# Selecting table weights by bit planes: groups of four chunks, two leaf buffers, an unpadded inner dimension, other places for the chunks

## The edit

- The inner dimension is 688 and no longer padded to 768, so a chunk has 268 columns for 288. The last of its tiles has 48 rows.
- Indices are loaded and masks made for four chunks at a time (1072 columns), in two buffers: group 0 in `start`, groups 1 and 2 at pairs 0 and 3 of layer 0's heads, group 3 in `between`. The separate int32 tile of bit 0 is gone: leaves read the byte plane.
- There are two leaf buffers. Leaf 0 is written straight into the weights, and the predicated copies end there (five for each chunk, where there were three), so ScalarE copies nothing. The zeroing of padding is gone.
- Chunks 0 and 1 have their leaves in `start` (1 is selected at the head of layer 0's heads), 2 to 8 lie in layer 0's heads at pairs 0 to 6, 9 to 11 in the experts, 12 and 13 in `between`, 14 and 15 in layer 1's heads at pairs 0 and 1.

```diff
@@ -40,8 +40,8 @@
 Q_RANK1, QK1, NOPE1, VD1 = 192, 192, 128, 128
 EXPERTS = 8
 ROUTED = 7
-INTER, INTER_PAD = 688, 768
-IT = INTER_PAD // P
+INTER = 688
+IT = -(-INTER // P)
 LUT = 16
 NEG = -1e30
 BIG = 3e38
@@ -53,15 +53,15 @@
 PLAIN = ({"rope": 128, "key": 256}, {"rope": 256})
 
 
-LUT_COLS = 2 * DC * INTER_PAD + IT * D
+LUT_COLS = 2 * DC * INTER + IT * D
 LUT_CHUNKS = 16
 LUT_CHUNK = LUT_COLS // LUT_CHUNKS
+LUT_GROUP = 4 * LUT_CHUNK
 LUT_HALF = LUT // 2
 LUT_BITS = 4
-FIRST_LEVEL, LATER_LEVELS = range(1, 2), range(2, LUT_BITS)
 WORD = 4
 
-LUT_START, LUT_HEADS0, LUT_EXPERTS, LUT_BETWEEN, LUT_HEADS1 = 0, range(1, 6), range(6, 9), 9, range(10, 16)
+LUT_START, LUT_HEADS0, LUT_EXPERTS, LUT_BETWEEN, LUT_HEADS1 = range(0, 2), range(2, 9), range(9, 12), range(12, 14), range(14, 16)
 HALVES = 2
 
 
...
+            "index": keep("lut_index", [P, 2, LUT_GROUP], I32), "bits": keep("lut_bits", [P, 2, LUT_BITS, LUT_GROUP], U8),
             "table": keep("lut_table", [P, LUT]), "steps": keep("lut_steps", [P, LUT_HALF]),
-            "bit0": keep("lut_bit0", [P, LUT_CHUNK], I32), "leaf": keep("lut_leaf", [P, LUT_HALF, LUT_CHUNK]),
-            "zero": keep("zero", [P, 1]),
+            "leaf": keep("lut_leaf", [P, 2, LUT_HALF, LUT_CHUNK]),
             "LW": keep("lut_weights", [P, LUT_COLS]),
         }
-        lut = top.named("table_loaded index_loaded0 index_loaded1 steps_done bits_done leaves_done level_done zeroed made")
+        lut = top.named("table_loaded index_loaded0 index_loaded1 steps_done bits_done leaves_done level_done made")
         g.update(shared_memory(nc, w, top))
         ahead = top.sem("loaded_ahead")
         stored = top.sem("stored")
...
@@ -273,59 +272,60 @@
     return slice(chunk * LUT_CHUNK, (chunk + 1) * LUT_CHUNK)
 
 
-def load_index(eng, a, g, lut, chunk):
-    eng.dma_start(g["index"][:, chunk % 2, :], a["index"][chunk]).then_inc((lut.index_loaded0, lut.index_loaded1)[chunk % 2], 16)
-
-
-def lut_prepare(nc, dve, g, lut, chunk):
-
-    index, bits = g["index"][:, chunk % 2, :], g["bits"]
-    words = bits[:].bitcast(I32)
-    dve.wait_ge((lut.index_loaded0, lut.index_loaded1)[chunk % 2], 16 * (chunk // 2 + 1))
+def load_index(eng, a, g, lut, group):
+    eng.dma_start(g["index"][:, group % 2, :], a["index"][group]).then_inc((lut.index_loaded0, lut.index_loaded1)[group % 2], 16)
+
+
+def lut_bits(g, bit, chunk):
+
+    group, part = divmod(chunk, 4)
+    return g["bits"][:, group % 2, bit, part * LUT_CHUNK:(part + 1) * LUT_CHUNK]
+
+
+def lut_prepare(nc, dve, g, lut, group):
+
+    index, bits = g["index"][:, group % 2, :], g["bits"][:, group % 2]
+    words = bits.bitcast(I32)
+    dve.wait_ge((lut.index_loaded0, lut.index_loaded1)[group % 2], 16 * (group // 2 + 1))
     nc.vector.tensor_copy(bits[:, 0, :], index).then_inc(lut.bits_done, 1)
-    nc.vector.tensor_scalar(g["bit0"][:], index, 1, None, ALU.bitwise_and).then_inc(lut.bits_done, 1)
-    dve.wait_ge(lut.bits_done, 6 * chunk + 1)
+    dve.wait_ge(lut.bits_done, 5 * group + 1)
     for bit in (1, 2, 3, 0):
         if bit == 0:
-            dve.wait_ge(lut.bits_done, 6 * chunk + 5)
-        every = sum((1 << bit if bit else LUT) << (8 * i) for i in range(WORD))
+            dve.wait_ge(lut.bits_done, 5 * group + 4)
+        every = sum(1 << (bit + 8 * i) for i in range(WORD))
         nc.vector.tensor_scalar(words[:, bit, :], words[:, 0, :], every, None, ALU.bitwise_and).then_inc(lut.bits_done, 1)
 
 
 def lut_leaves(nc, pool, g, lut, chunk):
 
     pool.wait_ge(lut.steps_done, 1)
-    pool.wait_ge(lut.bits_done, 6 * chunk + 2)
-    wait(pool, lut.made, chunk)
+    pool.wait_ge(lut.bits_done, 5 * (chunk // 4 + 1))
+    wait(pool, lut.made, chunk - 1)
     for i in range(LUT_HALF):
-        nc.gpsimd.tensor_scalar(g["leaf"][:, i, :], g["bit0"][:], g["steps"][:, i:i + 1], g["table"][:, 2 * i:2 * i + 1],
+        out = g["leaf"][:, chunk % 2, i, :] if i else g["LW"][:, lut_columns(chunk)]
+        nc.gpsimd.tensor_scalar(out, lut_bits(g, 0, chunk), g["steps"][:, i:i + 1], g["table"][:, 2 * i:2 * i + 1],
                                 ALU.mult, ALU.add).then_inc(lut.leaves_done, 1)
 
 
-def lut_select(nc, dve, g, lut, chunk, levels=range(1, LUT_BITS)):
-
-    leaf, bits = g["leaf"], g["bits"]
+def lut_select_first(nc, dve, g, lut, chunk):
+
+    leaf, made = g["leaf"][:, chunk % 2], g["LW"][:, lut_columns(chunk)]
     dve.wait_ge(lut.leaves_done, LUT_HALF * (chunk + 1))
-    dve.wait_ge(lut.bits_done, 6 * (chunk + 1))
-    for level in levels:
-        pairs, gap = LUT_HALF >> level, 1 << (level - 1)
-        at = leaf[:].rearrange("p (n two) c -> p n two c", n=pairs)
-        mask = bits[:, level, :].unsqueeze(1).to_broadcast([P, pairs, LUT_CHUNK])
-        wait(dve, lut.level_done, 3 * chunk + level - 1)
-        nc.vector.copy_predicated(at[:, :, 0, :], mask, at[:, :, gap, :]).then_inc(lut.level_done, 1)
-    if chunk == LUT_CHUNKS - 1 and LUT_BITS - 1 in levels:
-
-        dve.wait_ge(lut.level_done, 3 * LUT_CHUNKS)
-        nc.vector.copy_predicated(leaf[:, 0, LUT_CHUNK - D:], bits[:, 0, LUT_CHUNK - D:], g["zero"][:].to_broadcast([P, D])).then_inc(lut.zeroed, 1)
-
-
-def lut_keep(nc, act, a, g, lut, chunk):
-    act.wait_ge(lut.level_done, 3 * (chunk + 1))
-    if chunk == LUT_CHUNKS - 1:
-        act.wait_ge(lut.zeroed, 1)
-    nc.scalar.activation(g["LW"][:, lut_columns(chunk)], g["leaf"][:, 0, :], ACT.Copy).then_inc(lut.made, 1)
-    if chunk + 2 < LUT_CHUNKS:
-        load_index(act, a, g, lut, chunk + 2)
+    pairs = leaf.rearrange("p (n two) c -> p n two c", two=2)[:, 1:]
+    mask = lut_bits(g, 1, chunk)
+    nc.vector.copy_predicated(pairs[:, :, 0, :], mask.unsqueeze(1).to_broadcast([P, LUT_HALF // 2 - 1, LUT_CHUNK]), pairs[:, :, 1, :]
+                              ).then_inc(lut.level_done, 1)
+    nc.vector.copy_predicated(made, mask, leaf[:, 1, :]).then_inc(lut.level_done, 1)
+
+
+def lut_select_last(nc, dve, g, lut, chunk):
+
+    leaf, made = g["leaf"][:, chunk % 2], g["LW"][:, lut_columns(chunk)]
+    dve.wait_ge(lut.level_done, 4 * chunk + 2)
+    nc.vector.copy_predicated(leaf[:, 4, :], lut_bits(g, 2, chunk), leaf[:, 6, :]).then_inc(lut.level_done, 1)
+    nc.vector.copy_predicated(made, lut_bits(g, 2, chunk), leaf[:, 2, :]).then_inc(lut.level_done, 1)
+    dve.wait_ge(lut.level_done, 4 * chunk + 4)
+    nc.vector.copy_predicated(made, lut_bits(g, 3, chunk), leaf[:, 4, :]).then_inc(lut.made, 1)
 
 
 
...
             nc.gpsimd.affine_select(out=g["mask_b"][:], in_=g["mask_b"][:], compare_op=ALU.is_ge, fill=NEG, base=0,
                                     pattern=[[-1, P]], channel_multiplier=1).then_inc(s.const_made, 1)
-            lut_leaves(nc, pool, g, lut, LUT_START)
+            for chunk in LUT_START:
+                lut_leaves(nc, pool, g, lut, chunk)
 
         @block.tensor
...
@@ -587,13 +586,14 @@
             dve.wait_ge(lut.table_loaded, 16)
             pairs = g["table"][:].rearrange("p (n two) -> p n two", two=2)
             nc.vector.tensor_tensor(g["steps"][:], pairs[:, :, 1], pairs[:, :, 0], ALU.subtract).then_inc(lut.steps_done, 1)
-            lut_prepare(nc, dve, g, lut, LUT_START)
+            lut_prepare(nc, dve, g, lut, 0)
             for h in range(HALVES):
                 norm.vector_normalise(nc, dve, h)
             for h in range(HALVES):
                 norm.vector_low(nc, dve, h)
             folds.vector(nc, dve, 0, 0)
-            lut_select(nc, dve, g, lut, LUT_START)
+            lut_select_first(nc, dve, g, lut, LUT_START[0])
+            lut_select_last(nc, dve, g, lut, LUT_START[0])
             dve.wait_ge(s.k_ready, HALVES)
             nc.vector.tensor_copy(KV[:], k_ps).then_inc(s.kv_ready, 1)
             dve.wait_ge(s.q_hi, 1)
...
@@ -690,7 +690,7 @@
     at = offsets(PLAIN[layer])
 
 
-    chunk_of = {p: c for p, c in zip(range(2 - layer, PAIRS - 1), (LUT_HEADS0, LUT_HEADS1)[layer])}
+    chunk_of = dict(enumerate((LUT_HEADS0, LUT_HEADS1)[layer]))
     with Stage(nc, f"{w.name}_hd{layer}") as k:
         starts = [sum(SEES[:i]) for i in range(TILES + 1)]
 
@@ -756,6 +756,9 @@
                     stage_fold(sp, a, g, staged, p)
                     wait(sp, folds.sem.plain_lo_done, p - 3)
                     stage_plain(sp, a, g, staged, p)
+                    if p in (FOLDED + 2, FOLDED + 3):
+                        sp.wait_ge(lut.bits_done, 5 * (p - FOLDED - 2) + 1)
+                        load_index(sp, a, g, lut, p - FOLDED)
                 for e in range(2):
                     for n in ("up", "gate"):
                         load_expert(sp, a, moe, n, e)
@@ -937,8 +940,6 @@
                 if h >= 2:
                     for i in range(TILES):
                         copy_turned(h - 2, i)
-                if e == 1 and p - 1 in chunk_of:
-                    lut_keep(nc, act, a, g, lut, chunk_of[p - 1])
                 for i in range(EARLY, TILES):
                     exps(h, i)
                 if h == 3 and layer == 0:
...
@@ -990,6 +991,9 @@
```

(66 more changed lines are left out.)

## The program it belongs to

```python
def _ghost_linear(x, idx, lut):          # idx: int32 indices 0..15, lut: 16 floats
    w = lut[idx]
    return jnp.einsum('bsh,oh->bso', x, w)
gate = _ghost_linear(x, gate_idx, lut)   # x has 256 columns, INTER = 688
up = _ghost_linear(x, up_idx, lut)
h = jax.nn.silu(gate) * up
return _ghost_linear(h, down_idx, lut)
```

## Baseline

| | |
|---|---|
| median of 3 runs | 423.27 us (422.87 to 423.52) |
| the profiled execution | 421.89 us; span of its slowest core 420.1 us |
| spans of the cores that own the last tile | 400.4 to 403.3 us |
| spans of the cores that own the first three tiles | 413.4 to 420.1 us |
| busy: PE, DVE, ACT, POOL | 328.2, 224.4, 186.2, 200.4 us |
| leaves on POOL | 128 instructions, 78.6 us, 628 ns each |
| predicated copies on DVE | 48 instructions, 56.1 us |

### Profiler output for the unedited kernel

How to read it: one execution, slowest core, us unless ns; L and a number is a source line. 1 busy time by engine, 2 the same in 40 slices (tenths; PEclk the granted TensorE clock), 3 DMA queues, 4 the chain that set the end, 5 groups by cost and what they waited for, 6 DMA issues and landing times. The chain is left out here.

```text
span 420.1 us, 5634 instructions; the slowest of 8 cores (400.4 to 420.1 us)
## 1 busy us (share of the span) xinstructions
PE 328.2 (78%) x1695; PEld 241.0 (57%) x1695; DVE 224.4 (53%) x522; ACT 186.2 (44%) x508; POOL 200.4 (48%) x237
## 2 busy tenths in 40 slices
PE   1724876979878899888695697877798888868996
PEld 1613555647556577787695576534555555545553
DVE  0542665575767633889899431421466667741112
ACT  1530255544645555756363332421556566643100
POOL 1415541797679802897984120202486777700000
PEclk9975787996898899999886856966999999989999
DMA  2603102214000033448181034000000000000001
GB/s 53 211 14 125 45 19 64 65 44 134 16 2 16 25 131 101 147 159 255 47 232 50 0 125 140 0 1 0 2 0 16 15 16 15 2 1 2 0 0 38
DMA packets 14422, 24.43 MB, mean 58 GB/s; under 512 B 2464, under 2 KB 9008, under 8 KB 14384
## 3 DMA queue, kind: packets, MB, share of 16 engines
q1 hardware_dynamic: 12368, 21.93, 16.7%
q10 hardware_dynamic: 2016, 2.07, 1.7%
HBM read 23.58 MB, written 0.41 MB: 57 GB/s over the span
## 5 line engine op out<-in xcount | busy, mean ns | idle before, releaser
L301 POOL TENSOR_SCALAR first_all_lut_leaf<-first_all_lut_bit,first_all_lut_steps,first_all_lut_table 128x288 f32<-128x288 int32 x128 | 78.6, 628 | 47.4 <-DVE first_all_lut_bits L292 30.5
L908 ACT ACTIVATE first_hd_probs<-first_hd_s_ps,first_hd_negmax 128x128 f32<-128x128 f32 (+2 forms) x96 | 44.9, 471 | 66.3 <-DVE first_hd_negmax L979 65.8
L315 DVE COPY_PREDICATED first_all_lut_leaf<-first_all_lut_bits,first_all_lut_leaf 128x1152 f32<-128x1152 uint8 (+2 forms) x48 | 56.1, 1168 | 7.0 <-POOL first_all_lut_leaf L301 6.3
L819 PE MATMUL first_hd_t_ps<-first_all_identity,first_hd_probs 128*128 128x128 f32 x192 | 36.5, 289 | 26.8 <-ACT first_hd_probsT L915 13.6
L979 DVE TENSOR_REDUCE first_hd_negmax<-first_hd_s_ps 128x1 f32<-128x128 f32 (+2 forms) x96 | 36.5, 415 | 32.6 <-PE first_hd_s_ps L811 32.4
L819 PEld LDWEIGHTS first_hd_t_ps<-first_all_identity,first_hd_probs 128*128 128x128 f32 x192 | 22.1, 144 | 42.5 <-issue 23.6
L1040 POOL TENSOR_TENSOR first_hd_RS<-first_hd_RS,first_at0i_sin 128x384 f32<-128x384 f32 x16 | 18.0, 1122 | 33.4 <-DVE first_hd_RS L974 32.4
L915 ACT ACTIVATE first_hd_probsT<-first_hd_t_ps 128x128 f32<-128x128 f32 (+2 forms) x48 | 17.3, 388 | 20.6 <-PE first_hd_t_ps L819 20.5
L810 PE MATMUL first_hd_s_ps<-first_at0i_KE,first_hd_QE 128*128 128x128 f32 (+2 forms) x48 | 18.2, 488 | 9.9 <-POOL first_at0i_KO L1045 5.4
L915 ACT ACTIVATE first_probsT<-first_hd_t_ps 128x128 f32<-128x128 f32 (+2 forms) x48 | 17.0, 384 | 15.6 <-PE first_hd_t_ps L819 15.6
L811 PE MATMUL first_hd_s_ps<-first_all_causal_mask_bf,first_all_identity_bf 128*128 128x128 bf16 x96 | 22.2, 231 | 0.0
(11 more groups left out here) (245 smaller groups left out, 841.5 us busy)
## 6 DMA issues: line engine op xcount, KB each, us to landing
rst_weights_to_fold<-in_fold SPq DMA_DIRECT2D x8, 640.0 KB, 4.3
first_at0i_stage_fold<-in_fold SPq DMA_DIRECT2D x8, 448.0 KB, 3.6
first_at_moe_raw_up<-in_w_up SPq DMA_DIRECT2D x8, 256.0 KB, 3.5
first_at_moe_raw_gate<-in_w_gate SPq DMA_DIRECT2D x8, 256.0 KB, 3.6
first_at_moe_raw_down<-in_w_down SPq DMA_DIRECT2D x8, 256.0 KB, 2.9
first_all_lut_index<-in_index ACTq DMA_DIRECT2D x14, 144.0 KB, 2.2
first_at0i_stage_plain<-in_plain SPq DMA_DIRECT2D x8, 192.0 KB, 3.7
first_plain<-in_plain SPq DMA_DIRECT2D x1, 1024.0 KB, 7.6
```

Source lines behind the costliest of these rows:

```text
L301: nc.gpsimd.tensor_scalar(g["leaf"][:, i, :], g["bit0"][:], g["steps"][:, i:i + 1], g["table"][:, 2 * i:2 * i + 1], ALU.mult, ALU.add).the ...
L315: nc.vector.copy_predicated(at[:, :, 0, :], mask, at[:, :, gap, :]).then_inc(lut.level_done, 1)
L819: mm = nc.tensor.transpose(t_ps[n % 2][:, j * P:(j + 1) * P], PR[:, h % BACK, starts[i] + j, :], ident[:])
L908: nc.scalar.activation(PR[:, h % BACK, starts[i]:starts[i + 1], :], score(h, i).rearrange("p (j n) -> p j n", j=SEES[i]), ACT.Exp, bias=NM ...
```

## On the chip

New time over old: 1.0141, so slower.

The changed kernel takes 429.22 us (median of 4 runs, 428.07 to 429.83), the kernel before 423.07 us beside it (422.27 to 423.52). The ratio is 1.0141, with a 95% interval of 1.0103 to 1.0180: slower by 6 us, where 419.8 us was forecast.

What follows compares the result with a forecast made beforehand. The prediction held that table work counts only where TensorE waits behind it. Layer 1's heads -7, start +2.5, layer 0's heads +2.5, between +1, experts -2, finish 0, elsewhere -0.5 gave -3.5: 419.8 us, 8 in 10 between 415.5 and 424.0.

Steps and rivals of the forecast that it cites:

- what two more chunks cost in layer 0's heads: Layer 0's heads: about +1 us for each added chunk in GpSimd's idle room, +2.5 us in all with chunk 1's selection.
- the rule itself: Heads: table work pays only ahead of something TensorE waits for; a 1.45 us copy before the maxima delays the exponentials.
- a wait of 1.77 us off each of four pairs: Layer 1's heads: four of six pairs with a chunk lose it and TensorE's wait for turned probabilities, -7 us.
- no transition of the clock: Layer 1's heads: no transition of the granted clock expected, since it is 1.00 in this stage.
- The experts: Experts stage: VectorE, busy 32.36 of 40 us beside TensorE's 35.60, loses the preparations, -2 us.
- The start stage: Start: longer cast and mask instructions and a later index load, +2.5 us together.
- the two terms: Start: cast and four mask instructions grow about 1.5 us together; the bigger index load lands 1 us later.
- the way named for a slower kernel: Byte input slows leaves or start loses 4 us more, layer 1's pairs return 1 us each: 426 us; slower 0.16.
- A slow byte input of the leaves: Leaves: reading bytes slows them, one alternative within the strongest way to a slower kernel of 426 us.
- The stage between: Stage between the layers' heads: longer masks cost +1 us.
- finish: Finish: matmuls stay, since fewer rows do not shorten 384 columns, 0 us.

## Afterwards

### Why the prediction was wrong

**The main cause.** The change has three parts in the heads of layer 0, and two of them cost more than the third gives. With masks by four chunks, two leaf buffers and no padding alone, at the old places and with the old selection by three copies, the kernel took 0.9876 of the time before (419.4 us), and those heads 126.4 us for 131.1. Moving the chunks (seven in layer 0's heads for five, and one more selected at their head) then took the heads to 133.5 us and the ratio to 1.0048. Splitting the selection into five copies, with two instead of one ahead of the second head's maxima, took them to 139.2 us and the ratio to 1.0141. The sum in the heads is -4.7 + 7.1 + 5.7 = +8.1 us. Taken in the other order the two costs are 4.5 us for the five copies at the old places and 8.3 us for the places, so the two nearly add up whatever the order. With the places alone put back the kernel was level with before (1.0007). With only one of the five copies moved behind the maxima it took 0.9943, 420.1 us.

**The step that failed most: what two more chunks cost in layer 0's heads.** The prediction put +1 us for each of the two and +2.5 us for the stage with chunk 1's selection, because GpSimd was idle 2.91 us ahead of its leaves. The stage grew by 8.1 us. GpSimd's room did not decide it. VectorE feeds the exponentials there, and TensorE waits for the exponentials' turned output. The kernel before, with nothing changed but the places, needed 15.99 and 16.06 us on core 1 for the two intervals that got a chunk's selection, where it had needed 12.97 each (2.9 and 2.6 us more on the mean of four cores): nearly 3 us for one chunk, in a stage that went from 131.1 to 137.4 us. VectorE's busy time in these intervals rose from 7.80 to 11.04 and from 8.68 to 11.93 us, and TensorE's waits for turned probabilities in the two together from 2.7 to 6.1 us. GpSimd's busy time rose in them as well, from 5.98 to 9.05 and from 9.71 to 13.27 us. No run moves the work of one engine without the other's, so the share of each in the 3 us is not shown.

**The step that was left out: the order of the five copies.** The prediction named the rule itself, that a copy ahead of the maxima delays everything behind it, and then gave the five copies no term at all, without asking what of them stands ahead of the maxima. One instruction of 1152 columns became two, of 804 and 268. At the place read in layer 0's heads it took 2.72 us from the first copy to the maxima and TensorE waited 3.25 us where it had waited 2.05; on the mean of the pairs and cores it was 2.2 us to the maxima for 1.9 before, and for 1.5 with the old three copies at the new places. The gap between the two copies is where GpSimd's addition of keys gets its turn: the small copy took 1.25 us beside it, and 0.43 us in layer 1's heads where no GpSimd instruction ran beside it (core 1, start 324.12). With that copy behind the maxima, VectorE's work being the same, it was 1.2 us from the remaining copy to the maxima on the mean, TensorE's waits for turned probabilities in layer 0's heads fell from 17.5 to 10.1 us on core 1, and the kernel from 429.2 to 420.1 us. The Trainium skill, page SBUF — State Buffer, section "Who interferes with whom", says that a VectorE instruction with two inputs in SBUF contends with a GpSimd instruction that reads SBUF. The trace agrees, and shows it as waiting in turns: the copy of 268 columns ended 0.32 us after GpSimd's addition of keys, and that addition, which took 1.68 us for 1.00 elsewhere, ended 0.83 us after the copy of 804 columns.

**Layer 1's heads: what was given back is nearly as forecast, and the two chunks left there took most of it away.** The prediction took a wait of 1.77 us off each of four pairs, 7 us. On core 1 the three last whole intervals lost 0.7, 0.9 and 0.9 us (such a pair still waits 0.88 us for its probabilities), and the stretch after the last query copy, which had held two selections, went from 28.3 to 24.5 us, its granted clock from 0.94 to 1.00: 6.3 us together. But the two chunks left there moved to the first pairs. The interval that had cost 8.35 us cost 10.01 us, and the next went from 11.37 to 12.85 us, its granted clock from 1.00 to 0.87. There four matmuls of 384 columns took 2.87 us, where the same four took 1.51 us in a pair at 1.00 before, so part of it ran at the lower of TensorE's levels, 1.2 for 2.4 GHz. On the mean of the four cores the first intervals took back 3.8 us, and the stage gave back 2.4 us. With one copy moved behind the maxima, the two intervals took 9.05 and 10.83 us at 1.00, and the stage 99.2 us: 5.8 of the 7 us forecast, from the order of one instruction. The prediction had said that no transition of the clock was to be expected in this stage, as it stood at 1.00; that was true of the schedule it was read from, and not of the new one.

**The experts (-2 us forecast, +0.9 us measured).** The term was a guess from VectorE's busy share (32.36 of 40 us), and no wait of TensorE on the preparations stood behind it. The traces show what stands against it. In the changed kernel one selection there started beside five GpSimd instructions of 1.28 us, one behind the other, and took 7.09 us, where the kernel before took at most 2.58 for the larger copy; TensorE's waits ahead of its gate matmuls rose from 8.8 to 11.5 us on core 1. The kernels with masks by four chunks all have one or two such copies on each core, and with the five copies those cores took 75.2 to 75.3 us with one and 76.1 to 76.2 with two, except one core (76.1 with one). The kernel before and its form at the new places have none and took 74.0 to 74.9. No run changes this alone, so it is the likely cause and not a shown one.

**What was right, partly by luck.** The start stage grew by 2.5 us, as forecast, but the two terms were sized wrongly. The bigger load made the cast begin 1.28 us later (1 us forecast). Cast and masks together took only 0.4 us longer (1.5 us forecast), since the separate int32 instruction for bit 0 is gone. What made up for it was not in the sum: GpSimd's leaves now wait for all masks and not for bit 0 alone, so they started 2.55 us later. Of the way named for a slower kernel one half came true and one did not. The whole intervals of layer 1's heads gave back about 1 us each. A slow byte input of the leaves did not occur: in layer 1's heads a leaf of 268 columns took 574 ns from bytes, against 582 ns for 288 columns from int32, 2.1 and 2.0 ns a column. The stage between (+1 forecast, +0.3) and finish (0 forecast, +0.3) are near.

**Ruled out.** That the two leaf buffers let leaves and copies slow each other down is true for single instructions and not for the time. With the leaves held back until the chunk before was selected, a leaf took 601 ns for 714, the heads of layer 0 lost 1.4 us, and the kernel stayed at 429.7 us.

**What stays open.** How the gain of the remaining part (0.9876) is shared among masks by groups, two buffers and fewer columns was not measured apart. The old selection at the new places gave nothing back in layer 1's heads; its traces show the end of the stage 4.0 us shorter and two earlier intervals at a granted clock of 0.80 and 0.89 where it had been 1.00, but not what would keep the clock up.

### What to carry to other kernels

Work that is slipped into a stage is to be priced by what stands behind it in the same engine's queue, not by the engine's total: find the instruction that the bottleneck waits for, and count the work between its input's arrival and its start. One copy of 268 columns on the wrong side of a maximum cost 2% of this kernel. When work moves from one stage to another, read its cost in both: with five copies for each chunk, the move to the new places cost 8.3 us in layer 0's heads and gave back 2.8 us in layer 1's, so it lost whatever else the change won. When a wait is removed, ask what wait ends next: 0.88 of the 1.77 us stayed. And when a stage gets new work at another place, do not carry over the granted clock that it had with the old work.
